# Attention and a 4-bit feed-forward on eight cores: keys loaded as ready-made fp32 stacks instead of stacked through HBM, and the feed-forward's products in plain fp32

## The chip, the cores and the metric

One Trainium2 chip, all eight cores, each with 4 of the 32 batches. A core has five engines: PE (TensorE, matrix products; PEld is its weight load), DVE (VectorE), ACT (ScalarE), POOL (GpSimd) and SP (SyncE), which here only issues transfers. The cores exchange nothing. The metric is the device time in microseconds of the slowest core.

## The reference, cut to what matters

Per batch: 100 query rows `x` of 256, 361 context rows of 256, 16 heads of 16.

```
q = layernorm(x)                                  # per row
scores = einsum(q_heads, ctx_heads) + mask        # no 1/sqrt(d); the mask given is zero
weights = softmax(scores)                         # over the 361 keys
ctx_out = einsum(weights, ctx_heads)              # keys and values are the same tensor
x = x + relu(ctx_out @ wo_w.T + wo_b)
# feed-forward: every operand rounded to 4 bits (E2M1) by blocks of 16, with a scale max|block| / 6
h = silu(fp4(layernorm(x)) @ fp4(w_gate).T) * (fp4(layernorm(x)) @ fp4(w_up).T)     # 704 wide
x = x + fp4(h) @ fp4(w_down).T
```

## The kernel before, in words

Every engine has a list of instructions in an order written out by hand, and semaphores between the lists. What stands late in a list waits for all that stands before it.

**Scores.** They need more than one fp16 product. Keys and queries are each split in an fp16 high part and an fp16 rest, and three products (high by high, rest by high, high by rest) are made as one, by stacking the parts on 96 partitions: 3 blocks of 32 (a pair of heads has 32 rows). `key_stack` and `query_stack` hold these stacks for three batches at a time. A 97th partition carries ones (keys) and minus the row maximum (queries), so that the second pass of scores comes out of PE already shifted.

**Two passes.** `max_scores(b, h)` makes the 100x361 scores of a head, and DVE reads the negated maximum (`read_max`, L759); 16 heads a batch. When a batch's 16 maxima are there, they are turned and sent by DMA to the 97th row. `scores(b, n)` then makes transposed scores, 12 units a batch, and ACT takes exponentials (`exponentials`, L546). `attend` multiplies by the values, `sum_rows`, `turn_reciprocals`, `normalize_att` and `project` finish the attention, and `middle` starts the second layernorm.

**How the stacks are filled.** A DMA brings `key_t` (128 partitions). ACT casts it to `k_hi` (L511), and POOL makes `k_lo` (L381). Queries are turned first, and then split by ACT (L532) and DVE (L752). All four parts are spilled to HBM and read back onto the stack's partitions, three reads for keys and three for queries a batch, all on SP's one queue (`spill_keys`, `stack_keys`, `spill_queries`, `stack_queries`). Batch 0's maxima don't use the stack: they are taken of the high parts alone, from `q_hi` and `k_hi` (L1211). Batch 1's first maximum (L1204, L1206) is the first to use it.

**Fillers.** Products of ones into an unread bank (`fill_turn_bank`, L1045, and one ahead of each maximum of batches 1 and 2, L1204) keep PE going.

**Feed-forward.** Weights go through a rounding chain in three pieces: maxima of blocks on DVE, scales and ratio on POOL, three ACT passes (L558, L561, L563), adding and subtracting a large number, and two parts (`w_parts`, L418) in fp32r. Each part is turned on PE and copied by ACT (L568). Activations go through the same chain by batch (x) and by half batch (h, 8 units of 352 columns). Products are three fp32r products each (`split_product`, L1141): high by high, high by low, low by high.

## Time and profile before

| | us |
|---|---|
| median of three runs (lowest, highest) | 139.75 (138.7, 140.15) |
| the profiled execution | 139.19 |
| its span, first to last instruction of the slowest core (core 5) | 137.1 |
| spans of the eight cores | 133.7 to 137.1 |
| PE, DVE, ACT, POOL busy, share of the span | 80%, 69%, 53%, 52% |

2.1 us of the profiled time lie outside the span. A busy share is a mean over very different stretches: the page's slices of the span show idle stretches of DVE around 31 to 38 us and a nearly full DVE from 100 us on. A row of the timeline is one instruction or a run of equal ones: start, length, engine, line, operands. A row of the chain of waits has start, length and what the time went to.

### The profile page before, as it was taken

Reading aid. Unit: us, or ns where it says so; the run is one execution under the profiler, and the core shown is the slowest. Engines: PE = TensorE matmul, PEld = TensorE weight load, DVE = VectorE, ACT = ScalarE, POOL = GpSimd, SP = SyncE. Lnnn points to the kernel's source line nnn. Section 1 sums busy time; section 2 is a strip of 40 time slices with the busy share of each in tenths; the row PEclk is TensorE's granted clock in tenths of the full one; section 3 lists DMA queues with packets and bytes.
Section 4 is the critical chain, followed back from the end, with each engine's and each line's share of the span. In section 5 each row is a group of like instructions: output and inputs, shape, how many; then the busy total and the mean of one; then the engine's idle time right before and its main releaser. Section 6 shows DMA issues by size and latency. Waiting matters only on the chain.

```text
span 137.1 us, 2979 instructions; the slowest of 8 cores (133.7 to 137.1 us)
## 1 busy us (share of the span) xinstructions
PE 109.5 (80%) x1127; PEld 81.5 (59%) x1127; DVE 95.2 (69%) x208; ACT 73.2 (53%) x145; POOL 70.7 (52%) x85
## 2 busy tenths in 40 slices
PE   0002548994199999999998999999999989799981
PEld 0001212452067568788775676878888878798881
DVE  2415899930079806696589898358789998999921
ACT  3026809649007706774457899785863356645310
POOL 3030994992004999009672212006958769999400
PEclk9999999999856999999999999999999999999999
DMA  2999689999934997459340000000000000001011
GB/s 57 265 296 322 221 99 234 211 149 216 178 91 67 259 174 271 130 124 191 56 123 5 0 0 5 1 5 0 7 0 0 5 0 5 0 0 33 28 33 35
DMA packets 11999, 13.35 MB, mean 97 GB/s; under 512 B 4104, under 2 KB 10448, under 8 KB 11984
## 3 DMA queue, kind: packets, MB, share of 16 engines
q1 hardware_dynamic: 11984, 13.14, 41.6%
q8 instruction: 10, 0.16, 0.5%
q14 instruction: 5, 0.04, 0.1%
HBM read 10.40 MB, written 2.71 MB: 96 GB/s over the span
## 4 chain that ended last, share of the span: by engine, by line
PE 44%; DMA 21%; DVE 13%; issue 6%; ACT 5%; POOL 5%; SPq 4%; ACTq 0%; POOLq 0%; DVEq 0%
PE psum L1141 9%; DMA key_t<-in_keys_t 7%; DMA query_rows<-q_lo 6%; PE psum L1237 6%; PE psum L1045 5%; PE psum L1204 5%; PE psum L1206 5%; PE psum L1133 5%; DMA key_stack<-key_rows 4%; DMA key_rows<-k_hi 3%; PE psum L1081 3%; PE psum L1110 3%; DVE w_raw L808 2%; PE psum L1089 2%; DVE w_g L814 2%
## 5 line engine op out<-in xcount | busy, mean ns | idle before, releaser
L759 DVE TENSOR_REDUCE neg_max<-psum 100x1 f32<-100x361 f32 x64 | 30.3, 522 | 14.0 <-PE psum L1206 13.8
L546 ACT ACTIVATE probs<-psum 128x400 f32<-128x400 f32 (+1 forms) x48 | 22.8, 507 | 15.2 <-PE psum L1237 15.0
L1045 PE MATMUL psum<-ones 128*128 128x361 f16 x74 | 17.6, 351 | 1.4 <-ACT wd_lo L568 0.8
L418 POOL TENSOR_TENSOR w_part_hi<-w_g,w_top 128x1536 fp32r<-128x1536 f32 (+1 forms) x3 | 8.2, 2738 | 18.1 <-DVE w_g L802 18.1
L1206 PE MATMUL psum<-key_stack,query_stack 96*100 96x361 f16 x48 | 16.7, 355 | 0.4 <-DVE neg_max L759 0.3
L1204 PE MATMUL psum<-ones 128*100 128x361 f16 x32 | 11.9, 373 | 4.9 <-DMA key_stack<-key_rows 4.9
L1237 PE MATMUL psum<-query_stack,key_stack 97*128 97x200 f16 (+1 forms) x96 | 15.0, 258 | 0.4 <-ACT probs L546 0.2
L1045 PEld LDWEIGHTS psum<-ones 128*128 128x128 f16 x74 | 7.8, 108 | 8.1 <-issue 4.6
L1237 PEld LDWEIGHTS psum<-query_stack,key_stack 97*128 97x128 f16 (+1 forms) x96 | 9.0, 113 | 4.3 <-ACT probs L546 1.3
L1141 PE MATMUL psum<-wgu_hi,x_hi 128*100 128x352 f32 x32 | 10.8, 338 | 0.0
L1211 PE MATMUL psum<-k_hi,q_hi 32*100 32x361 f16 x16 | 7.3, 531 | 4.3 <-DVE neg_max L759 2.5
L1133 PE MATMUL psum<-probs,val_ones 128*17 128x100 f32 (+1 forms) x384 | 10.6, 251 | 0.0
L1141 PE MATMUL psum<-wgu_lo,x_hi 128*100 128x352 f32 x32 | 10.3, 323 | 0.0
L1141 PE MATMUL psum<-wgu_hi,x_lo 128*100 128x352 f32 x32 | 10.3, 323 | 0.0
L1052 PE MATMUL psum<-ident,mask_sum 100*1 100x100 f32 x1 | 0.3, 322 | 11.2 <-ACT w_g L597 11.2
L385 POOL TENSOR_TENSOR w_raw<-w_raw,w_inv 128x1536 f32<-128x1536 f32 (+1 forms) x3 | 8.2, 2732 | 1.7 <-DVE w_inv L788 1.7
L426 POOL TENSOR_TENSOR x_ratio<-x_val,x_inv 100x256 f32<-100x256 f32 x4 | 2.5, 622 | 12.5 <-DVE x_inv L834 12.5
L1204 PEld LDWEIGHTS psum<-ones 128*100 128x100 f16 x32 | 4.5, 142 | 6.9 <-DMA key_stack<-key_rows 5.3
L1133 PEld LDWEIGHTS psum<-probs,val_ones 128*17 128x17 f32 (+1 forms) x384 | 7.8, 97 | 1.5 <-issue 0.6
L418 POOL TENSOR_TENSOR w_part_lo<-w_g,w_scale 128x1536 fp32r<-128x1536 f32 (+1 forms) x3 | 8.2, 2736 | 0.0
L1206 PEld LDWEIGHTS psum<-key_stack,query_stack 96*100 96x100 f16 x48 | 6.6, 138 | 2.2 <-DVE neg_max L759 1.0
L435 POOL TENSOR_TENSOR w_g<-w_g,h_scale 100x352 f32<-100x352 f32 x8 | 6.5, 811 | 2.7 <-DVE w_g L814 2.7
(110 smaller groups left out, 278.5 us busy)
## 6 DMA issues: line engine op xcount, KB each, us to landing
key_stack<-key_rows SPq DMA_DIRECT2D x12, 180.5 KB, 5.7
val_ones<-in_values SPq DMA_DIRECT2D x4, 408.0 KB, 4.1
key_t<-in_keys_t SPq DMA_DIRECT2D x4, 361.0 KB, 10.0
query_stack<-query_rows SPq DMA_DIRECT2D x12, 100.0 KB, 4.7
w_raw<-in_w_gate SPq DMA_DIRECT2D x1, 768.0 KB, 9.9
w_raw<-in_w_up SPq DMA_DIRECT2D x1, 768.0 KB, 11.9
key_rows<-k_hi SPq DMA_DIRECT2D x4, 180.5 KB, 5.6
key_rows<-k_lo SPq DMA_DIRECT2D x4, 180.5 KB, 7.1
```

Source lines behind the costliest of these rows:

```text
L385: nc.gpsimd.tensor_tensor(by_block(w_raw[i][:, :]), by_block(w_raw[i][:, :]), per_block(w_inv[i][:, :], P, w_n[i]), ALU.mult).then_inc(s[" ...
L418: nc.gpsimd.tensor_tensor(by_block(w_part[k][:, 0:w_n[i]]), by_block(w_g[i][:, :]), per_block((w_top, w_low)[k][i][:, :], P, w_n[i]), ALU. ...
L435: nc.gpsimd.tensor_tensor(by_block(deq[k][i][:, :]), by_block(grid[k][i][:, :]), per_block(scale[k][i][:, :], S, widths[k]), ALU.mult).the ...
L546: nc.scalar.activation(probs[kt][0:rows, j, :, :].rearrange("p g q -> p (g q)"), psum[0:rows, SCORE + n % 2, 0:GS * S], ACT.Exp).then_inc( ...
L759: nc.vector.tensor_reduce(neg_max[b % 2][:, h:h + 1], psum[0:S, MAXB + (H * b + h) % MAX_BANKS, 0:L], AX.X, ALU.max, negate=True).then_inc ...
L1045: nc.tensor.matmul(psum[:, TURN, 0:cols], ones[:, 0:P], ones[:, 0:cols], start=True, stop=True)
L1133: last = nc.tensor.matmul(att_bank[PAIR * j:PAIR * j + VW, g * S:(g + 1) * S], val_ones[b][0:rows, kt, h * VW:(h + 1) * VW], probs[kt][0:r ...
L1141: product = nc.tensor.matmul(dst, lhs(l, k), rhs(r, k), start=(first and i == 0), stop=(last and i == len(terms) - 1))
L1204: nc.tensor.matmul(dst, ones[:, 0:S], ones[:, 0:L], start=True, stop=True)
L1206: last = nc.tensor.matmul(dst, query_stack[0:SPLIT_ROWS, b % STACKS, a, c, :], key_stack[0:SPLIT_ROWS, b % STACKS, a, :], start=True, stop ...
L1211: last = nc.tensor.matmul(dst, q_hi[0][rows, half, c, :], k_hi[0][rows, half, :], start=True, stop=not masked)
L1237: last = nc.tensor.matmul(dst, key_stack[0:used, b % STACKS, a, n0:n0 + rows], query_stack[0:used, b % STACKS, a, :, :].rearrange("p c q - ...
```

## The change

1. The host lays the keys out as fp32 stacks: each of the three blocks of 32 partitions holds the same keys, so a batch's keys are 1083 KB in place of 361. They come in two halves of four pairs (`load_keys(b, k)`), into two slots (`key_3`). ACT casts all 96 partitions straight into `key_stack` (`high_keys`), and POOL (in one case of eight DVE) takes the difference on the first block in place (`low_keys`, 32 partitions by 1444).
2. Queries are normalised, then split while they still have their rows on partitions (`high_queries` on ACT, `low_queries` on POOL), and the three parts are turned together by PE with an fp16 identity. ACT copies the result into `query_stack` twice, with a head mask (`mask_queries`).
3. All spills and stack reads through HBM are gone. Batch 0's maxima use the stack as well.
4. `x` and the mask come in the host's layout and in two row shares, 96 and 4; batch 0's `x` comes first.
5. The feed-forward's operands stay fp32, with one fp32 product in place of three fp32r ones. Silu is made of tanh on ACT and two DVE operations. The copies of low parts (`low_x`, `low_h`, `w_parts`' second) are gone; `invert` now has a DVE multiplication ahead of the reciprocal, and POOL's scale is off that chain. The two extra ACT passes on the weights are one DVE operation (`w_magic`).
6. Two banks for maxima in place of three, six `probs` tiles in place of three, other banks for gate, up, h and down, other orders on all engines, and other fillers: 25 ones products stand at PE's very start.

```diff
-            def spill(src, dst, done):
-            def stack(src, dst, r, done):
+            def load_keys(b, k):
+                if b >= KEY_SLOTS:
+                    sp.wait_ge(k_low[b - KEY_SLOTS][k], 1)
+                pairs = slice(k * JS, (k + 1) * JS)
+                sp.dma_start(key_3[b % KEY_SLOTS][0:ROWS3, pairs, :], keys_t[b][:, pairs, :]).then_inc(key_loaded[b][k], 16)
+            def load_mask():
+                for rows in SHARES:
+                    sp.dma_start(mask_t[rows, :, :], mask[rows]).then_inc(mask_loaded, 16)
...
+            def low_keys(b, k):
+                pool.wait_ge(s["k_high"], 2 * b + k + 1)
+                pairs = slice(k * JS, (k + 1) * JS)
+                low = key_stack[0:PAIR, b % STACKS, pairs, :]
+                nc.gpsimd.tensor_tensor(low, key_3[b % KEY_SLOTS][0:PAIR, pairs, :], low, ALU.subtract).then_inc(k_low[b][k], 1)
+            def low_queries(b):
...
+                nc.gpsimd.tensor_tensor(parts[:, :, 1, :], q_norm[b % 2][:, :].rearrange("s (a d) -> s a d", d=PAIR), parts[:, :, 0, :],
+                                        ALU.subtract).then_inc(s["q_low"], 1)
...
+            def high_keys(b, k):
...
+                nc.scalar.copy(key_stack[0:ROWS3, b % STACKS, pairs, :], key_3[b % KEY_SLOTS][0:ROWS3, pairs, :]).then_inc(s["k_high"], 1)
+            def mask_queries(b, k):
+                act.wait_ge(s["q_turned"], 2 * b + k + 1)
...
+                for c in range(2):
+                    nc.scalar.activation(query_stack[0:ROWS3, b % STACKS, k * JS:(k + 1) * JS, c, :], q_turn.rearrange("p (a q) -> p a q", a=JS),
+                                         ACT.Copy, scale=head_mask[0:ROWS3, c:c + 1]).then_inc(s["q_masked"], 1)
...
-                nc.scalar.activation(silu[u % slots["h"]][:, :], gate[u % len(SETS)], ACT.Silu).then_inc(s["silu_ready"], 1)
+                nc.scalar.activation(tanh[u % slots["h"]][:, :], gate[u], ACT.Tanh, scale=0.5).then_inc(s["tanh_ready"], 1)
...
+            def invert_of(inv_ap, amax_ap, name, n):
+                dve.wait_ge(s[f"{name}_amaxed"], n)
+                nc.vector.tensor_scalar(inv_ap, amax_ap, RAISED / 6.0, RAISED * TINY, ALU.mult, ALU.min).then_inc(s[f"{name}_raised"], 1)
+                dve.wait_ge(s[f"{name}_raised"], n)
+                nc.vector.reciprocal(inv_ap, inv_ap).then_inc(s[f"{name}_inverted"], 1)
+            def w_magic(i):
+                dve.wait_ge(s["w_abs"], i + 1)
+                nc.vector.tensor_scalar(w_g[i][:, :], w_g[i][:, :], LEAST, None, ALU.max).then_inc(s["w_magic"], 1)
+            def gated(u):
...
+                nc.vector.scalar_tensor_tensor(silu[i][:, :], tanh[i][:, :], 1.0, gate[u], ALU.add, ALU.mult).then_inc(s["h_gated"], 1)
...
-                terms = [(l, r, k) for k in steps for l, r in ((0, 0), (0, 1), (1, 0))]
...
+                for k in range(HALVES):
+                    last = nc.tensor.matmul(dst[u], x_t[b % slots["x"]][:, k, :], wgu[:, k, cols], start=(k == 0), stop=(k == HALVES - 1))
...
+                for k, (_, rows) in enumerate(PART_TILES):
+                    last = nc.tensor.matmul(down_bank[b], h_t[u % slots["h"]][0:rows, k, :], wd[0:rows, part * PT + k, :],
+                                            start=(part == 0 and k == 0), stop=(part == PARTS - 1 and k == PT - 1))
```

**POOL, from the first key work to the first weight piece done.** Before (`k_lo` is the keys' low part; the number behind a name is its buffer; `w_raw0` is w_gate):

```order
L381 TENSOR_TENSOR k_lo0<-key_t0,k_hi0 128x722
L381 TENSOR_TENSOR k_lo1<-key_t1,k_hi1 128x722
L385 TENSOR_TENSOR w_raw0<-w_raw0,w_inv0 128x1536
L391 TENSOR_SCALAR w_scale1<-w_scale1 128x96
L393 TENSOR_SCALAR w_inv1<-w_scale1 128x96
L385 TENSOR_TENSOR w_raw1<-w_raw1,w_inv1 128x1536
L404 TENSOR_TENSOR w_raw0<-w_raw0,w_g0 128x1536
```

POOL in the changed kernel, the same stretch (L309 is `low_keys`, L314 `low_queries`):

```order
L309 TENSOR_TENSOR key_stack<-key_3_0,key_stack 32x1444
L328 TENSOR_SCALAR w_scale0<-w_scale0 128x96
L319 TENSOR_TENSOR w_raw0<-w_raw0,w_inv0 128x1536
L314 TENSOR_TENSOR q_parts1<-q_norm1,q_parts1 100x8x32
L314 TENSOR_TENSOR q_parts0<-q_norm0,q_parts0 100x8x32
L309 TENSOR_TENSOR key_stack<-key_3_1,key_stack 32x1444 x2
L309 TENSOR_TENSOR key_stack<-key_3_0,key_stack 32x1444
L324 TENSOR_TENSOR w_raw0<-w_raw0,w_g0 128x1536
```

Seven long key instructions of 1444 elements stand on POOL where four of 722 stood, and between batch 0's and batch 1's stands a weight piece.

**DVE, in batch 0's maxima and up to batch 1's first.** Before (L759 is `read_max`, L784 `w_maxima`, L788 and L789 `w_invert`, L752 the queries' low part):

```order
L759 TENSOR_REDUCE neg_max<-psum 100x1
L784 TENSOR_REDUCE w_scale<-w_raw 128x96
L759 TENSOR_REDUCE neg_max<-psum 100x1 x6
L788 RECIPROCAL w_inv<-w_inv 128x96
L789 TENSOR_SCALAR w_top<-w_scale 128x96
L759 TENSOR_REDUCE neg_max<-psum 100x1 x6
L784 TENSOR_REDUCE w_scale<-w_raw 128x88
L752 SCALAR_TENSOR_TENSOR q_lo<-psum,head_mask,q_hi 128x2x100 x2
L759 TENSOR_REDUCE neg_max<-psum 100x1 x2
```

DVE in the changed kernel (L683 is `read_max`, L712 and L714 `invert_of`, L725 `w_magic`):

```order
L664 SCALAR_TENSOR_TENSOR q_shift<-q_moment,q_rstd 100x3
L683 TENSOR_REDUCE neg_max<-psum 100x1 x10
L707 TENSOR_REDUCE w_scale<-w_raw 128x96
L683 TENSOR_REDUCE neg_max<-psum 100x1 x2
L712 TENSOR_SCALAR w_inv<-w_scale 128x96
L714 RECIPROCAL w_inv<-w_inv 128x96
L725 TENSOR_SCALAR w_g<-w_g 128x1536
L683 TENSOR_REDUCE neg_max<-psum 100x1 x2
```

The shift for batches 1 to 3, a whole-row `w_magic` and the multiplication of `invert_of` now stand between the maxima; the queries' low part has left DVE.

## Rows read from the trace of the kernel before

**Rows 1.** The page: two engines' slices of the span, the granted clock, and the transfer rate.
```profile
PE   0002548994199999999998999999999989799981
DVE  2415899930079806696589898358789998999921
PEclk9999999999856999999999999999999999999999
GB/s 57 265 296 322 221 99 234 211 149 216 178 91 67 259 174 271 130 124 191 56 123 5 0 0 5 1 5 0 7 0 0 5 0 5 0 0 33 28 33 35
```

**Rows 2.** Chain of waits: start us, us, what; the start, and PE's later pieces.
```profile
22.18 7.74 DMA query_rows<-q_lo
...
31.17 6.08 DMA key_stack<-key_rows
37.30 0.54 PE psum L1204
...
47.26 3.24 PE psum L1045 x20
...
66.10 1.73 PE psum L1110 x8
...
94.44 1.93 PE psum L1141 x12
...
128.91 2.36 PE psum L1141 x18
```

**Rows 3.** Timeline of ACT: start us, us, line; the idle time and its end in brackets.
```profile
9.59 1.41 ACT L597 ACTIVATE w_g<-mask_t 100x1444 f32<-100x1444 f32 x1 [7.59 <-DMA mask_t<-in_mask]
...
78.96 1.38 ACT L558 ACTIVATE w_g<-w_raw 128x1408 f32<-128x1408 f32 x1
80.37 1.47 ACT L561 ACTIVATE w_g<-w_g,minus_least 128x1408 f32<-128x1408 f32 x1
81.88 1.47 ACT L563 ACTIVATE w_g<-w_g,least 128x1408 f32<-128x1408 f32 x1
...
92.23 0.90 ACT L546 ACTIVATE probs<-psum 128x400 f32<-128x400 f32 x2 [0.27 <-PE psum L1237]
...
96.58 0.90 ACT L546 ACTIVATE probs<-psum 105x400 f32<-105x400 f32 x2 [1.07 <-PE psum L1237]
97.50 1.28 ACT L587 ACT_TABLE_LOAD   x1
```

**Rows 4.** Timeline of PE and DVE in batch 0's maxima.
```profile
14.39 0.81 PE L1211 MATMUL psum<-k_hi,q_hi 32*100 32x361 f16 x2 [1.83 <-ACT q_hi L532]
...
18.36 1.74 DVE L784 TENSOR_REDUCE w_scale<-w_raw 128x96 f32<-128x1536 f32 x1
20.02 2.72 DVE L759 TENSOR_REDUCE neg_max<-psum 100x1 f32<-100x361 f32 x6
22.66 0.73 DVE L788 RECIPROCAL w_inv<-w_inv 128x96 f32<-128x96 f32 x1
```

**Rows 5.** Timeline: DVE instructions beside POOL's, twice the same operation w_top.
```profile
14.83 3.06 POOL L381 TENSOR_TENSOR k_lo<-key_t,k_hi 128x722 f16<-128x722 f32 x2
15.61 0.83 DVE L789 TENSOR_SCALAR w_top<-w_scale 128x96 int32<-128x96 int32 x1
23.32 0.14 DVE L789 TENSOR_SCALAR w_top<-w_scale 128x96 int32<-128x96 int32 x1
70.28 2.59 POOL L385 TENSOR_TENSOR w_raw<-w_raw,w_inv 128x1408 f32<-128x1408 f32 x1
70.35 2.54 DVE L739 SCALAR_TENSOR_TENSOR f_shift<-f_moment,f_rstd 100x1 f32<-100x1 f32 x1 [0.31 <-POOL f_rstd L368]
```

**Rows 6.** Groups by line: shapes, count, busy us, mean ns, idle before.
```profile
L1204 PE MATMUL psum<-ones 128*100 128x361 f16 x32 | 11.9, 373 | 4.9 <-DMA key_stack<-key_rows 4.9
L404 POOL TENSOR_TENSOR w_raw<-w_raw,w_g 128x1536 f32<-128x1536 f32 x2 | 6.9, 3435 | 0.0
L802 DVE TENSOR_TENSOR w_g<-w_g,w_raw 128x1536 f32<-128x1536 f32 x2 | 3.5, 1748 | 0.0
L568 ACT CAST wgu_hi<-psum 128x512 fp32r<-128x512 f32 x4 | 2.4, 592 | 1.6 <-PE psum L1081 1.5
L568 ACT CAST wgu_hi<-psum 128x192 fp32r<-128x192 f32 x4 | 1.3, 318 | 5.0 <-PE psum L1081 5.0
```

More of the change, by code:

```diff
@@ new lines, in _ @@
+            mask_queries(1, 0)
+            normalize_queries(3)
+            high_keys(2, 0)
+            high_queries(3)
+            mask_queries(1, 1)
+            turned_max(0)
+            mask_queries(2, 0)
+            mask_queries(2, 1)
+            high_keys(2, 1)
+            for n in range(0, 8):
+                exponentials(0, n)
+            turned_max(1)
+            for n in range(8, 12):
+                exponentials(0, n)
+            high_keys(3, 0)
+            copy_att(0)
@@ L639, in _ @@
+            mask_queries(3, 0)
+            w_copy(0, 0)
+            for n in range(0, 2):
+                exponentials(1, n)
+            w_abs(1)
+            mask_queries(3, 1)
             for n in range(2, 4):
                 exponentials(1, n)
-            w_copy(0, 7)
-            for n in range(4, 10):
-                exponentials(1, n)
+            high_keys(3, 1)
+            exponentials(1, 4)
+            w_copy(0, 1)
+            exponentials(1, 5)
+            turned_max(2)
+            exponentials(1, 6)
@@ L951, in _ @@
-            w_grid(2)
             invert("x", 1)
@@ new lines, in attend_and_feed @@
+                turn_reciprocals(0, after=("weights", 0))
+                for n in range(2, 4):
+                    scores(1, n)
+                for h in range(12, 14):
+                    max_scores(2, h)
+                project(0, after=("reciprocals", 0))
+                for h in range(14, 16):
+                    max_scores(2, h)
+                scores(1, 4)
+                fill(1)
+                scores(1, 5)
+                attend(1, 0)
+                turn_weights(0, 1, after=("projection", 0))
@@ L1360, in attend_and_feed @@
-                for h in range(11, 14):
-                    max_scores(3, h)
-                project(1, after=("reciprocals", 1))
-                max_scores(3, 14)
-                turn_x(0, after=("maxima", 2))
-                attend(2, 0)
-                max_scores(3, 15)
-                turn_weights(1, 4, after=("projection", 1))
+                for h in range(9, 11):
+                    max_scores(3, h)
+                for n in range(4, 6):
+                    scores(2, n)
+                turn_weights(1, 0, after=("weights", 3))
@@ L1480 @@
     out = nc.dram_tensor("out", (B, S, D), F32, kind="ExternalOutput").ap()
[L1482 to L1484 removed]
+    xattn_ffn(nc, *args, out)
     r = run_bass_kernel_spmd(nc, maps, core_ids=list(range(CORES)))
```

1260 lines of the change are left out of this document (582 added, 678 removed).

## The prediction

> **What bounds the kernel now.** I read the slices first. PE and DVE both fall to 1 and 0 around 31 to 38 us, and PE's clock is granted at a lower share right after it (digits 8, 5, 6) [rows 1]. The chain of waits says why: 7.74 us are a spill of queries and 6.08 us a read of the key stack, and batch 1's first maximum starts at 37.30 when that has landed [rows 2]. The first maximum of all starts at 14.39 [rows 4], the last exponential ends at 97.48 [rows 3], and the span ends at 137.1. So there are four marks, and I move each: first maximum (14.4), batch 1's first maximum (37.3), last exponential done (97.5), end (137.1). In the last stretch both PE and DVE are at 8 or 9 in every slice but the last [rows 1].
>
> **Mark 1, first maximum: 14.4 to 13.0.** Only 100 KB of x and 564 KB of mask stand ahead of the first keys. Before, ACT's pass over the mask started at 9.59, on its DMA, issued at 1.19, with 400 KB of x ahead [rows 3]. Bounds: the rate of the second slice, 265 GB/s, gives 664 KB in 2.5 us after some 2.5 us of start, so 5; and as slow as before is 9.6. I take 7.2, the middle. The Trainium skill (DMA: Bandwidth & Descriptors, "Why a DMA increments its semaphore by 16 and not by 1") says that the number of DMA engines is the largest up to 16 that divides the slowest dimension, so 100 rows use 10 and the new share of 96 uses 16. By that rule the mask would be down near 5.5 us and the sum 1.7 us lower; no row here shows how many engines a transfer uses.
>
> Then, on ACT: mask 1.4 and its accumulator (8.8), two masked copies of 400 columns at 0.45, as exponentials of 400 columns have (9.7), the cast of 96x1444 at 1.4, as the mask's 1444 columns have (11.1) [rows 3]. DVE's difference over 1444 elements is about 1.65 by 1.75 for 1536 [rows 6] (12.75), and PE starts (13.0).
>
> **Mark 2, batch 1's first maximum: 37.3 to 32.0.** Nothing goes through HBM, and what is left is DVE's list: 16 reads at 2.72/6 = 0.45 (7.2), two weight maxima at 1.7 (3.4), two reciprocals at 0.7 with a short multiplication at 0.14 (1.7), the shift (0.2), and w_magic over 1536 elements: 1.75 at most, as a two-input operation has, and hardly under half of it; I take 1.0 [rows 4 to 6]. Sum 13.5, so 26.5 without a wait. Against it stand waits that rows 5 show: w_top took 0.83 while POOL worked on keys and 0.14 else, and a shift of one column took 2.54 while a POOL instruction of 2.59, begun 0.07 earlier, ran. A DVE instruction with two SBUF inputs, or a tensor_scalar, starts when POOL's long one ends. POOL now has low_keys of 1444: 2 x 1.53 = 3.1 each [rows 5], and weight passes of 2.6 to 3.4 [rows 5, 6]. Laying DVE's list beside POOL's in that stretch, the first invert meets low_keys(0,1) (0.5), the second meets low_keys(1,1) (3.0) and w_magic meets low_keys(2,0) (2.0 to 2.4): 5.5. That gives 32.0. POOL's own list isn't late: low_keys(1,0) ends near 25. Data isn't either: up to the second half of batch 1's keys 3.9 MB must come, 15.5 us at the 265 to 322 GB/s of rows 1.
>
> **Mark 3, last exponential: 97.5 to 82.9.** First exponential: after 16 more reads (7.2) and the turn of the maxima, 39.5. From there I take ACT's list as the bound: 48 exponentials at 0.45 (21.6) [rows 3]; two casts of keys at 1.4 (2.8); four masked copies (1.8); three copies of att (1.4, 400 columns again); eight copies of turned weights, 4 x 0.59 + 4 x 0.32 (3.6) [rows 6]; two w_abs (2.9), of which the two further passes (1.47 each) are gone [rows 3]; a dozen short ones, at 0.2 to 0.6 (3.3 as an estimate from the 0.32 for 192 columns). Sum 37.4: 76.9. To it 6.0 of stalls: w_grid(1) and the first f_shift each meet a long POOL instruction (3.0 and 2.5), DVE then frees no bank, and with two banks PE stands still before its next maximum and with it the scores behind it; 0.5 for a project, 1.73 long [rows 2]. 82.9. Removed in this stretch, and part of why PE isn't the bound: 32 ones products at 0.15 (4.9; 0.373 in rows 6 is latency, the rate is 361 columns at 2.4 GHz), the run of 20 (3.24) [rows 2], 24 ahead of turned weights, of which few come back; and the half clock after the idle stretch.
>
> **The end: 137.1 to 127.7.** Before, 39.6 us follow on the last exponential. PE is the fuller engine there. One fp32 product of 256 columns is two records, 8 records in 1.73, so 0.43; for 352 columns 0.595. A unit of gate and up has four: 2.38, for 12 fp32r products at 1.93 [rows 2]. Eight units now stand behind the last exponential where seven stood: 19.0 - 13.5 = +5.5. Down: 6 x 0.43 = 2.6 a batch for 2.36 [rows 2], +1.0. Half of the last weight piece's turns and their ones go: -1.3. Sum 44.8 after 82.9. DVE isn't worse off: a unit loses low_h and gains gated and a short multiplication (about +0.3 x 8), x loses low_x and a scale (about -0.5 x 4). The table load of 1.28 in front of silu [rows 3] goes if tanh shares a table with the exponential; PE had other work then, so I count nothing.
>
> Outside the span 2.1 stay: **129.8** against the profiled 139.19. The median shown is 0.4% above that execution, so I predict **130.0**. Within 1% is about what a measurement can't tell from no change.
>
> **The rivals.**
> - *POOL doesn't hold DVE up* (0.2). If the orders dodge the meetings, 5.5 and 6.0 fall away: 118.5, or about 122 if half of them stay. For it: the meetings depend on tenths of a microsecond. Against: rows 5 have two in places where the list was also written by hand.
> - *Keys are three times as large and come late* (0.15). high_keys(2,0) stands on ACT ahead of mask_queries(1,1), on which batch 1's second half and batch 0's turned maxima wait. It needs 5.6 MB. At 290 GB/s they are there near 21.5, at the 200 of the poorer slices of rows 1 near 30, where ACT wants them at 24. That costs 6 to 8: 136 to 138. For it: eight cores pull at once. Against: packets grow from 2888 to 5776 bytes, and the HBM writes are gone.
> - *POOL's low keys become the bound: slower* (0.1). Nobody has run a 32-partition pass of 1444 with fp16 input and output in place; rows 5 give 2.1 ns an element for fp32 and fp16 in, fp16 out. Batch 2's first half ends POOL's fourth such pass near 31, and read there at 39. If a pass costs more than 5 us rather than 3.1, the four push past it, and the three after it add theirs: at 6.2 us about +12, 142.
> - *DVE bounds the feed-forward* (0.1). DVE is at 9 nearly throughout there [rows 1], and gated, value_h and the multiplications meet more of POOL's short instructions: +4 to +6, 134 to 136.
> - *The mask lands by 5.5* (0.1). Then every mark is 1.7 earlier, first maximum 11.3, and the time 128.3, as long as DVE's list binds from there. For it: the rate of 265 GB/s would allow 5. Against: the row of before is at 9.6. This is the rule of the skill's DMA page above, as a time.
> - *The forecast* (0.35), 126 to 134.
>
> *That the change does not do what it says* would need spills left over; the order of transfers has none.
>
> **Range and chances.** The range reaches over the quick rival and the late keys: 119 to 138; outside lie the POOL rival and a tail of the first. The forecast's own range is 126 to 134. Faster by over 1% (under 138.3): forecast, first rival, early mask, DVE rival and half of the late keys, 0.82. Within 1%: 0.08. Slower: 0.10.
>
> **What the changed profile would show.** Batch 1's first maximum at 29 to 34 with PE's releaser DVE or POOL, no key_rows queue, no lower clock at 37 to 44. DVE rows of w_magic, w_grid, invert of 2 to 3 us beside POOL's (if all are short, the first rival). low_keys near 3.1. ACT busy at 9 from 40 to 80. Gate and up at 2.4 a unit. The forecast is wrong if ACT waits for key_3's DMA, if low_keys is over 5, or if what follows on the last exponential is under 40 or over 49.

## The result: slower by 4%

The changed kernel takes 145.13 us (median of 4 runs, 144.42 to 145.99) beside 139.95 for the kernel before in the same runs. The ratio is 1.041, 95% interval 1.031 to 1.052: slower, where 130.0 and "faster" had been forecast. The profiled execution took 145.0 us, 143.2 of them its span.

Ratios and intervals, here and below, compare only executions in the faster of two states that eight-core kernels show here, while medians of times take in all; where "no interval" stands, no ratio is given (in the faster state were one of four executions of d3_attend, and one of seven, at 136.43 us, of the kernel before beside g1_banks and g2_nofill).

The page of the slowest core, as in [rows 1]: two engines' slices, the granted clock, the transfer rate.

```profile
PE   6954999841999999995999959997999998975992
DVE  4006699899799988798536975307867999999411
PEclk9998569997589999999559985569999999999999
GB/s 58 206 255 303 238 293 289 254 134 7 33 339 268 113 0 0 5 1 5 0 0 5 1 0 5 0 0 5 2 0 0 0 0 7 2 0 29 29 33 33
```

A slice is 3.6 us. PE still has two low slices at 29 to 36 (4, 1), and its clock is at a lower share in four places, near 16, 38, 71 and 90, where [rows 1] have one. The groups, with their columns as in [rows 6]:

```profile
L683 DVE TENSOR_REDUCE neg_max<-psum 100x1 f32<-100x361 f32 x64 | 31.4, 525 | 5.8 <-PE psum L1081 4.6
L481 ACT ACTIVATE probs<-psum 128x400 f32<-128x400 f32 (+1 forms) x48 | 22.3, 504 | 16.3 <-PE psum L1104 15.8
L309 POOL TENSOR_TENSOR key_stack<-key,key_stack 32x1444 f16<-32x1444 f32 x7 | 20.3, 2916 | 3.1 <-ACT key_stack L436 3.1
L436 ACT CAST key_stack<-key 96x1444 f16<-96x1444 f32 x8 | 11.2, 1396 | 5.4 <-DMA key<-in_keys_t 5.3
```

POOL's low keys take 2.92 us each (forecast 3.1) and ACT's casts 1.40 (forecast 1.4), but ACT waits 15.8 us for PE's scores: it isn't the bound.

All eight cores of the profiled executions, median (lowest to highest), in us. Maxima are told by DVE's read, some 0.6 us behind PE's matmul. "Between, behind" is the stretch from the first to the last exponential, and the one behind the last; the clock is the granted mean of 65 to 95 us.

| kernel | first max read | batch 1's first | first exp. | last exp. done | between, behind | clock 65-95: median (lowest) |
|---|---|---|---|---|---|---|
| before | 16.4 | 36.5 (34.9-38.2) | 40.2 | 95.9 (94.1-97.5) | 55.8, 39.5 | 1.00 (1.00) |
| changed | 14.5 | 33.1 (32.1-34.6) | 41.9 | 93.6 (89.7-97.7) | 51.4, 46.2 | 0.86 (0.72) |
| c1_fill | 14.6 | 33.7 (32.9-34.4) | 41.8 | 90.4 (89.3-93.3) | 48.6, 45.5 | 1.00 (1.00) |
| c2_low | 14.9 | 29.0 (27.5-33.3) | 37.3 | 85.0 (82.7-92.4) | 46.7, 45.5 | 0.94 (0.83) |
| c3_split | 14.7 | 29.7 (27.9-30.4) | 37.6 | 91.8 (88.9-94.7) | 54.1, 45.5 | 0.83 (0.77) |
| e3_silu | 14.3 | 32.9 (32.2-34.6) | 41.1 | 89.7 (88.7-91.0) | 48.6, 43.4 | 1.00 (1.00) |
| f1_all | 14.3 | 28.7 (27.7-30.3) | 38.5 | 85.3 (84.4-86.8) | 46.9, 43.4 | 1.00 (1.00) |
| g2_nofill | 14.2 | 28.6 (27.6-31.7) | 36.4 | 85.2 (84.2-88.2) | 48.8, 42.2 | 1.00 (0.91) |

The row of c2_low is an execution of 139.65 us, 4 us over its quickest; its core 6, on which ACT waited for keys until 31.0, sets the upper ends.

Two things differ most from the forecast: the last exponential (82.9 forecast), and the wide spread between cores, which goes with their clocks. The stretch behind the last exponential has grown about as forecast (44.8), though for another cause.

### The profile page after: what moved, and what is told of

It reads as the page before. It is cut to its first block, busy times and chain, and to the rows that moved or that the text cites. A ratio compares the mean times of both kernels' runs of the same rounds, so it can differ in the third digit from the quotient of the medians.

```text
span 143.2 us, 2770 instructions; the slowest of 8 cores (136.5 to 143.2 us)
## 1 busy us (share of the span) xinstructions
PE 121.6 (85%) x1052; PEld 76.6 (54%) x1052; DVE 101.6 (71%) x204; ACT 73.1 (51%) x142; POOL 79.4 (55%) x80
## 4 chain that ended last, share of the span: by engine, by line
PE 42%; DVE 30%; DMA 13%; issue 5%; SPq 5%; ACT 2%; POOL 1%; DVEq 0%; POOLq 0%; ACTq 0%
DMA w_raw<-in_w_up 13%; PE psum L1081 8%; PE psum L1024 6%; PE psum L1104 6%; PE psum L1002 4%; PE psum L1067 4%; PE psum L1033 4%; DVE w_raw L735 3%; DVE neg_max L683 3%; DVE x_ratio L735 3%; PE psum L982 3%; DVE w_g L729 3%; PE psum L944 3%; DVE w_g L740 2%; DVE h_scale L747 2%
## 5 line engine op out<-in xcount | busy, mean ns | idle before, releaser
L683 DVE TENSOR_REDUCE neg_max<-psum 100x1 f32<-100x361 f32 x64 | 31.4, 525 | 5.8 <-PE psum L1081 4.6
L481 ACT ACTIVATE probs<-psum 128x400 f32<-128x400 f32 (+1 forms) x48 | 22.3, 504 | 16.3 <-PE psum L1104 15.8
L944 PE MATMUL psum<-ones 128*128 128x361 f16 x99 | 28.4, 391 | 2.1 <-POOL eps L286 1.4
L309 POOL TENSOR_TENSOR key_stack<-key,key_stack 32x1444 f16<-32x1444 f32 x7 | 20.3, 2916 | 3.1 <-ACT key_stack L436 3.1
L1033 PE MATMUL psum<-wgu,x_t 128*100 128x352 f32 x64 | 20.9, 462 | 1.3 <-DVE w_raw L754 0.7
L1081 PEld LDWEIGHTS psum<-key_stack,query_stack 96*100 96x100 f16 x64 | 8.4, 138 | 18.7 <-DVE neg_max L683 14.7
L1033 PEld LDWEIGHTS psum<-wgu,x_t 128*100 128x100 f32 x64 | 10.0, 166 | 7.8 <-ACT x_t L510 1.1
L436 ACT CAST key_stack<-key 96x1444 f16<-96x1444 f32 x8 | 11.2, 1396 | 5.4 <-DMA key<-in_keys_t 5.3
L1067 PE MATMUL psum<-wd,key 128*100 128x256 f32 (+1 forms) x48 | 11.4, 382 | 2.2 <-DVE y_out L766 2.2
L324 POOL TENSOR_TENSOR w_raw<-w_raw,w_g 128x1536 f32<-128x1536 f32 (+1 forms) x3 | 10.0, 3345 | 4.1 <-DVE w_g L725 4.1
L333 POOL TENSOR_TENSOR w_raw<-w_g,w_scale 128x1536 f32<-128x1536 f32 (+1 forms) x3 | 8.2, 2733 | 6.3 <-DVE w_g L729 6.3
L467 ACT ACTIVATE query_stack<-psum,head_mask 96x400 f16<-96x400 f32 x16 | 8.6, 585 | 2.7 <-PE psum L959 2.7
L1002 PE MATMUL psum<-wo_t,att_raw 128*100 128x256 f32 x32 | 8.4, 407 | 0.2 <-DVE att_raw L696 0.2
```

Of the source, the lines that this page charges most:

```text
L309: nc.gpsimd.tensor_tensor(low, key_3[b % KEY_SLOTS][0:PAIR, pairs, :], low, ALU.subtract).then_inc(k_low[b][k], 1)
L324: nc.gpsimd.tensor_tensor(w_raw[i][:, :], w_raw[i][:, :], w_g[i][:, :], ALU.add).then_inc(s["w_rounded"], 1)
L436: nc.scalar.copy(key_stack[0:ROWS3, b % STACKS, pairs, :], key_3[b % KEY_SLOTS][0:ROWS3, pairs, :]).then_inc(s["k_high"], 1)
L481: nc.scalar.activation(probs[(KT * b + kt) % PROBS][0:rows, j, :, :].rearrange("p g q -> p (g q)"), psum[0:rows, SCORE + n % SCORE_BANKS, ...
L683: nc.vector.tensor_reduce(neg_max[b % 2][:, h:h + 1], psum[0:S, MAXB + (H * b + h) % MAX_BANKS, 0:L], AX.X, ALU.max, negate=True).then_inc ...
L944: nc.tensor.matmul(psum[:, SPARE, 0:L], ones[:, 0:P], ones[:, 0:L], start=True, stop=True)
```

## Where the time goes in the changed kernel

DVE on core 1, at the turn to batch 1 (start us, us, line; idle time before it in brackets):

```profile
29.05 1.99 DVE L712 TENSOR_SCALAR w_inv<-w_scale 128x96 f32<-128x96 f32 x1
31.08 0.75 DVE L714 RECIPROCAL w_inv<-w_inv 128x96 f32<-128x96 f32 x1
31.75 2.92 DVE L725 TENSOR_SCALAR w_g<-w_g 128x1536 f32<-128x1536 f32 x1
34.59 0.96 DVE L683 TENSOR_REDUCE neg_max<-psum 100x1 f32<-100x361 f32 x2
```

POOL and PE beside it:

```profile
28.06 5.79 POOL L309 TENSOR_TENSOR key_stack<-key,key_stack 32x1444 f16<-32x1444 f32 x2
...
35.16 0.54 PE L1081 MATMUL psum<-key_stack,query_stack 96*100 96x361 f16 x1 [3.19 <-DVE neg_max L683]
```

The first tensor_scalar ends when POOL's first low-key pass does (31.0), w_magic 0.8 us after the second (33.85), which is about its own work: w_magic on w_down, 8% narrower and beside nothing, took 0.89. PE's next maximum waits 3.19 us for its bank. The Trainium skill (SBUF — State Buffer, "SBUF: two separate sides") says that VectorE and GpSimd share a port pair as an exclusive lock, held for a whole instruction, against a VectorE instruction with two SBUF inputs or in a 2-port perf mode. These rows, of tensor_scalar passes, agree with such a lock (1.99 and 2.92 us); which mode they run in no row shows.

What PE's clock does after such a wait, in windows of core 1 (window, then its length and the busy time of PE, PEld, DVE, ACT and POOL with counts, granted clock, DMA share, GB/s):

```profile
30.00:35.00 5.00, 0.56 (x4) 0.13 (x2) 4.97 (x4) 1.43 (x3) 4.10 (x3) 0.89 0.07 25
35.00:40.00 5.00, 4.81 (x21) 2.53 (x22) 4.13 (x10) 2.52 (x6) 3.16 (x1) 0.50 0.23 62
...
65.00:70.00 5.00, 3.91 (x51) 3.14 (x52) 3.42 (x7) 2.44 (x6) 4.02 (x4) 0.80 0.01 3
70.00:75.00 5.00, 5.00 (x50) 3.83 (x50) 2.37 (x6) 2.48 (x5) 2.59 (x2) 0.52 0.00 0
80.00:85.00 5.00, 3.42 (x50) 2.35 (x48) 4.79 (x5) 2.54 (x7) 3.17 (x1) 1.00 0.00 0
85.00:90.00 5.00, 5.00 (x53) 3.97 (x52) 2.01 (x5) 1.72 (x4) 2.74 (x4) 0.51 0.01 3
90.00:95.00 5.00, 5.00 (x73) 3.69 (x72) 1.33 (x4) 2.54 (x7) 2.08 (x3) 0.50 0.00 0
```

The clock falls from the upper level (2.4 GHz, 1.00) to the lower (1.2 GHz, 0.50) where PE was idle shortly before: for 3.19 us from 32.0, 1.59 from 64.5 and 1.58 from 83.1. The first fall comes near 33.9, still in the wait, the second near 68 and the third near 85, when PE works again. With PE fully busy at half rate, DVE and ACT are busy for 1.3 to 2.5 of 5 us: PE is then the bound. On core 0 the stalls at 62 and 78 are as long (1.59, 1.58) and the clock stays at 1.00 there. Its last exponential is done at 89.7 instead of 97.7; 2.4 of these 8.0 us it was ahead at its first exponential, the other 5.6 lie between. Which core loses changes from execution to execution (core 1's mean clock was 0.892 in this one and 0.946 in the one of 145.99 us); what decides it no run shows. The time is that of the slowest of eight.

## The experiments

**First four: one cause each.** They start from the changed kernel. Fillers where TensorE stands still:

```diff
+                fill(4)
                 turn_max(0, after=("queries", 3))
-                fill(1)
+                fill(14)
...
+                fill(8)
                 max_scores(3, 3)
...
+                fill(8)
                 turn_weights(1, 3, after=("projection", 1))
```

> The changed kernel with 34 more fillers on TensorE, where it stood still in the trace: 4 ahead of turning batch 0's maxima and 14 behind it, 8 ahead of maximum 3 of batch 3, 8 ahead of the last turning of w_up. Theory A (the lost time is clock: TensorE stands still behind a maximum's bank, and the clock granted after that is the lower one): the granted clock of 65 to 100 us rises from 0.76 to 0.91 on most cores to 0.95 or more on all, the slowest core's last exponential comes at about 91 instead of 97.7, and the kernel takes 137 to 140 us, about as before the change. Theory B (the waits of VectorE behind GpSimd cost by themselves, the clock is by the way): the waits of 3.2 and 1.6 us stay, the time stays at 143 to 146 us. Theory C (the start: batch 1's x and the mask's flag come late): no change, as this edit leaves the start alone.

Ratio 0.9965 (0.989 to 1.004), from 1.041. Theory A holds: every core has 1.00 from 65 to 95 us (the table), and the last exponential on core 1 is done at 90.8. PE's waits behind DVE are still there; fillers run in them. The 4.5% between the two ratios, some 6 us, were clock. The slowest core of this execution is another case. On core 4 the loads came late: DVE waited for w_up until 29.73, ACT for batch 2's keys until 32.24. Its chain runs from w_up's transfer over 22 fillers (4.7 us), the first exponential came at 44.6 (median 41.8), and its span of 138.7 sets the 140.58.

GpSimd's low keys of batches 1 to 3 on 16 columns (the other low keys are left out):

```diff
-                nc.gpsimd.tensor_tensor(low, key_3[b % KEY_SLOTS][0:PAIR, pairs, :], low, ALU.subtract)
+                cols = slice(0, 16) if b else slice(0, L)
+                nc.gpsimd.tensor_tensor(low[:, :, cols], key_3[b % KEY_SLOTS][0:PAIR, pairs, cols], low[:, :, cols], ALU.subtract)
```

> The changed kernel with GpSimd's subtractions for the low keys of batches 1 to 3 cut to 16 of 361 columns (the low keys beyond those columns are left out), so five passes of 2.9 us become five of about 0.2: 13.5 us less on GpSimd, and VectorE meets none of them. Theory B (VectorE stands behind GpSimd's long subtractions, and TensorE behind VectorE with two banks): waits of 3.2 us at 32 and of 1.6 us at 64 go, the last exponential comes 5 to 7 us earlier on every core, and with the clock kept as well 10 us earlier on the slowest: 134 to 137 us. Theory A alone: TensorE's stalls go too and so does the lower clock, 137 to 140 us. Rival D (no such coupling; the stage is bound by TensorE's and ScalarE's own lists): 143 us or more.

Ratio 0.963 (0.950 to 0.976). Six passes fell to 0.3 to 0.4 us each (the expectation said five and 0.2). Batch 1's first maximum comes at 29.0 instead of 33.1, 14.1 us behind the first maximum: the 13.5 of DVE's list in the prediction. Without the meetings with low keys the last exponential is at 85.0, though the clock of 65 to 95 us was 0.94. The interval is wide.

Each low-key pass in four pieces:

```diff
+                for j in range(JS):
+                    one = slice(k * JS + j, k * JS + j + 1)
+                    low = key_stack[0:PAIR, b % STACKS, one, :]
+                    last = nc.gpsimd.tensor_tensor(low, key_3[b % KEY_SLOTS][0:PAIR, one, :], low, ALU.subtract)
+                last.then_inc(k_low[b][k], 1)
```

> The changed kernel with each of GpSimd's subtractions for the low keys cut into four, one pair of heads in each (0.73 us instead of 2.9, the same work). Theory B with the wait ending at the end of the GpSimd instruction that VectorE meets: VectorE's passes beside it take at most 0.9 us more instead of 2.9, the stall at 32 falls from 3.2 to under 1.5 us, the one at 64 goes, and the kernel takes 137 to 141 us. If VectorE has to stand behind the whole row of them (each new piece takes the port again at once): no change, 144 to 146 us. Added cost of 18 more GpSimd instructions: about 1 us on its list.

Ratio 1.010 (1.003 to 1.017), from 1.041. Batch 1's first maximum at 29.7, as if the low keys weren't there. w_magic took 0.90 beside the pieces instead of 2.92. But now GpSimd is the one that waits, and its list is full from 25 to 65 us:

```profile
L312 POOL TENSOR_TENSOR key_stack<-key,key_stack 32x361 f16<-32x361 f32 x28 | 27.9, 1024 | 0.0
```

28 pieces cost 27.9 us where 7 passes cost 20.3. w_gate's dequantisation then ends at 47.0, and PE waits 1.3 us for it; at the last maximum's read (71.2; 72.9 in c1_fill) 1.7 of the 4 us are left, and the clock still falls (0.83).

The start, other orders on DVE (and low_keys(0, 1) ahead of q_deviations(1) on POOL):

```diff
-            query_moments(1)
             flag_mask()
-            query_moments(2)
             low_keys(0, 0)
+            query_moments(1)
+            query_moments(2)
             query_moments(3)
```

> The changed kernel with VectorE's list in another order at the start: the mask's flag and the low keys of the first half of batch 0 ahead of the moments of queries 1 to 3, and on GpSimd the low keys of the second half ahead of those deviations. Theory C (the first maximum waited for batch 1's x, in whose way the flag stood): first maximum at 13.4 to 14 instead of 15.5 on the core that was slowest, batch 1's first maximum 1 to 2 us earlier, and the time 1 to 2 us less: 143 to 144 us. Rival: batch 1's queries come late instead, since their deviations now stand behind 2.9 us of low keys, and the gain is lost by batch 1's first maximum: 145 us.

Ratio 1.021 (1.004 to 1.037). Theory C is not borne out: the first maximum is read at 14.9 (14.1 to 15.5; median of the changed kernel 14.5), batch 1's at 33.7. PE made the first maximum at 12.7 to 14.0, median 13.4 (13.0 to 15.2, median 14.1, in the changed kernel), but the moved moments now stood ahead of its read (on core 0 until 15.0). Whether the ratio's gain is real can't be told from its width.

**Next four: do they add up, and which engine binds?**

> The run with more fillers (c1_fill) and the run with the other order at the start (c4_start) in one kernel. If their causes are two and add up: first maximum at 14 to 15 on every core, clock 0.96 and up, 0.5 to 1 us less than c1_fill's 140.3 with the kernel before at 141.5: a ratio of 0.985 to 0.995. If the start is bound by when the keys land, not by the order: 0.995 to 1.0, the same as c1_fill.

c1_fill and c4_start together: 140.2 us beside 139.24 (no interval), last exponential at 89.9. The start gave nothing that shows.

> As d1_fillstart, with the low keys' subtractions cut into four as well (c3_split). c3_split had batch 1's first maximum 4.4 us earlier (30.2 against 34.6 on core 1) and gave it back by the last maximum (72.3 against 76 to 77). Theory B: with the clock kept the two add up, the last exponential at 87 to 88, ratio 0.97 to 0.985. Theory E (behind batch 1's maxima TensorE's own list is the bound and GpSimd's list is now full from 25 to 65 us, so an earlier start isn't carried through): ratio 0.985 to 1.0, last exponential at 88.5 to 90.

All three: ratio 1.011 (1.003 to 1.020). Last exponential at 89.2: the early 4 us don't reach it. It says no more than that something behind batch 1's maxima binds.

c1_fill with half of attend's products left out, and with half of the fp32 gate and up products left out:

```diff
-                for g in range(GS):
+                for g in range(0, GS, GS - 1):
...
-                for k in range(HALVES):
-                    last = nc.tensor.matmul(dst[u], x_t[b % slots["x"]][:, k, :], wgu[:, k, cols], start=(k == 0), stop=(k == HALVES - 1))
+                last = nc.tensor.matmul(dst[u], x_t[b % slots["x"]][:, 0, :], wgu[:, 0, cols], start=True, stop=True)
```

> c1_fill with eight of the sixteen value products of each piece of attend left out (4.8 to 5 us of TensorE's work, 12 times 0.4, between the first exponential and the last; nothing less on ScalarE, VectorE or GpSimd). Theory E (TensorE's list is the bound from the first exponential to the last, not ScalarE's as the prediction took it): the stretch from the first exponential to the last, 48.6 us in c1_fill, falls by 3 to 5 us, and the time by as much. The prediction's step (ScalarE's list, 37.4 us, is the bound): it falls by less than 1 us.

142.18 us in the profiled execution and 145.0 to 146.0 in three more, beside 139.24 (no interval). On core 2, where the clock held, 48.3 us lie between the exponentials instead of 48.6, with 4.8 us less for PE to do: Theory E falls for this stretch, by this one core. On the other cores the mean clock was 0.915 to 0.95, though every filler was there. So PE had less to do and a lower clock, and even the quickest execution took 2 us more than c1_fill's median of 140.3.

> c1_fill with the second of the two fp32 matmuls of each gate and up product left out (16 times 0.6 = 9.6 us of TensorE's work). If TensorE bounds the stretch behind the last exponential (45.5 us), it falls by 6 to 9 us. If VectorE does (9.8 of 10 busy from 105 to 125): by 1 to 3 us, what lies ahead of the first h passes. I take something between, 3 to 5 us: TensorE bounds it up to about 110, VectorE behind that.

Ratio 0.998 (0.992 to 1.004). Behind the last exponential 44.2 us at best instead of 45.4. 9.6 us less of fp32 products gave about 1 (the forecast of 3 to 5 missed): PE's products do not bound the feed-forward.

**What binds between the last maximum and the last exponential.** Of the 42 us from 42 to 84, c1_fill's chain of waits has 22 to 25 on PE, 13 to 18 on DVE and 3 on ACT, over the eight cores. On core 1 (start us, us, what) it meets these DVE passes; w_g L729 is w_grid, x_ratio L735 the rounding of x, and f_shift belongs to the second layernorm:

```profile
60.49 3.74 DVE w_g L729
...
69.85 1.40 DVE f_shift L664
...
76.65 3.41 DVE x_ratio L735
...
82.59 1.48 DVE w_g L729
84.07 3.04 DVE f_shift L664
```

and POOL in the same places:

```profile
59.70 2.92 POOL L309 TENSOR_TENSOR key_stack<-key,key_stack 32x1444 f16<-32x1444 f32 x1
...
68.65 2.59 POOL L319 TENSOR_TENSOR w_raw<-w_raw,w_inv 128x1408 f32<-128x1408 f32 x1
...
76.59 3.18 POOL L324 TENSOR_TENSOR w_raw<-w_raw,w_g 128x1408 f32<-128x1408 f32 x1 [2.10 <-DVE w_g L725]
...
84.50 2.59 POOL L333 TENSOR_TENSOR w_raw<-w_g,w_scale 128x1408 f32<-128x1408 f32 x1
```

A shift of one column takes 3.04 us (0.15 beside nothing), and the rounding of x 3.41 (0.4). Hence theory F, and for the end theory H; w_down's three passes were cut like this, with `w_round` and `w_dequantize` alike:

```diff
+            def pieces_of(i):
+                n = 4 if i == 2 else 1
+                return [(w_n[i] // n * k, w_n[i] // n * (k + 1)) for k in range(n)]
...
+                for c, e in pieces_of(i):
+                    last = nc.gpsimd.tensor_tensor(by_block(w_raw[i][:, c:e]), by_block(w_raw[i][:, c:e]),
+                                                   per_block(w_inv[i][:, c // QB:e // QB], P, e - c), ALU.mult)
```

> d2_fillsplit (fillers, start, all low keys in four pieces) with GpSimd's three passes over w_down (ratio, round, dequantize) cut into four pieces too. Theory F (c1_fill's chain from the last maxima to the last exponential stands in VectorE's short passes behind GpSimd's long ones: x's rounding 3.41 at 76.65, w_grid(2) 1.48, f_shift(1) 3.04 at 84.07, f_shift(0) 1.40 at 69.85; beside nothing they would take 0.4, 1.5, 0.05 and 0.05): with pieces of 0.7 to 0.9 us each of them waits at most one piece, the last exponential comes 3 to 5 us earlier than in d2_fillsplit (87.7 to 90.9), ratio 0.975 to 0.985. Rival G (TensorE's own order is the bound there, as attend and projection follow each other on it): no change, ratio 1.00 to 1.01.

Ratio 1.004 (0.998 to 1.010), last exponential at 88.4: the forecast 3 to 5 us did not come.

> d1_fillstart (fillers, start) with only those GpSimd passes cut into four that the chain met after 60 us: the last low keys and the three over w_down. Theory F: f_shift(0), x's rounding, f_shift(1) and the grid of w_up wait at most 0.9 us each, together 6 to 7 us less waiting, of which 3 to 5 us reach the last exponential (d1_fillstart: 88.5 to 91.2, forecast here 85 to 87.5), ratio 0.97 to 0.98. Rival G: the same as d1_fillstart. Batch 1's first maximum stays at 32 to 34.5 by both.

Ratio 1.010 (1.003 to 1.018), no gain. Its chain on core 7 shows two reasons:

```profile
67.56 2.67 DVE f_shift L679
...
78.39 1.23 PE psum L959 x8
```

The waits at 76 and 84 have gone from it. But the shift at 67 stood behind all four pieces of the ratio pass (3.01 us for the four), and the eight fillers that had hidden a stall at 78 stood on the chain, now that there was no stall. From 70.7 to 86.7 this chain is on PE almost throughout. And on seven of eight cores the clock fell at 70 to 80 behind the longer wait.

The silu by ScalarE's own function in place of tanh and a DVE pass:

```diff
-                nc.scalar.activation(tanh[u % slots["h"]][:, :], gate[u], ACT.Tanh, scale=0.5).then_inc(s["tanh_ready"], 1)
+                nc.scalar.activation(tanh[u % slots["h"]][:, :], gate[u], ACT.Silu).then_inc(s["tanh_ready"], 1)
...
-                nc.vector.scalar_tensor_tensor(silu[i][:, :], tanh[i][:, :], 1.0, gate[u], ALU.add, ALU.mult).then_inc(s["h_gated"], 1)
...
-                nc.vector.scalar_tensor_tensor(val["h"][i][:, :], silu[i][:, :], 0.5, up[u], ALU.mult, ALU.mult).then_inc(s["h_valued"], 1)
+                nc.vector.scalar_tensor_tensor(val["h"][i][:, :], tanh[i][:, :], 1.0, up[u], ALU.mult, ALU.mult).then_inc(s["h_valued"], 1)
```

> d1_fillstart with the gate's silu taken by ScalarE's Silu again, in place of tanh and a pass of VectorE: eight passes of 0.5 us less on VectorE, one table load more on ScalarE (1.28 us). d4_ffnhalf took 9.6 us of TensorE's work away and left the stretch behind the last exponential at 44.4 to 45.4 us instead of 45.5, so VectorE's list bounds it (theory H): 3 to 4 us less there, 41.5 to 42.5 us, and ratio 0.98 to 0.99. If what bounds it is the latency from engine to engine of each unit's round: 0 to 1 us less. If the table load lands on the path: 1.3 us of it is given back.

Ratio 0.994 (0.989 to 1.000). Behind the last exponential 43.4 instead of 45.4 or 45.5 us: 2 us of the 4 that DVE no longer works. Theory H holds, at half the size.

> e2_wsplit and e3_silu in one. If F and H both hold and add up: 6 to 9 us less than d1_fillstart, the last exponential at 85 to 87.5 and 41.5 to 42.5 us behind it, ratio 0.94 to 0.955, faster than both kernels. If they don't add up (TensorE, freed of two waits, becomes the bound with its fp32 products): 0.96 to 0.98.

Ratio 0.987 (0.977 to 0.997), last exponential at 89.8, as without the pieces.

**The waits one by one.** f1_all puts the fillers, the start, Silu and the pieces together, with the eight fillers at 78 dropped, the ratio pass whole again, and the shift moved to where DVE meets POOL in any case:

```diff
@@ GpSimd's list
             w_round(1)
+            f_deviations(0)
             low_keys(3, 1)
             w_dequantize(1)
             w_scale_of(2)
-            f_deviations(0)
@@ VectorE's list
+            f_shifts(0)
             w_grid(1)
```

> Fillers (without the eight that e2_wsplit's chain ran through at 78), the start, Silu on ScalarE, all low keys and w_down's round and dequantize in four pieces, and the first f deviation on GpSimd ahead of the last low keys, its shift ahead of w_grid(1), so that VectorE no longer meets w_down's ratio pass with it (1.4 to 2.8 us at 67 to 70). If both bound the stretch in turn (waits behind GpSimd and TensorE's list): last exponential at 84.5 to 87, 43.5 us behind it, ratio 0.955 to 0.97. If TensorE's list bounds it alone by now: 86.5 to 88, ratio 0.975 to 0.985.

132.6 us beside 138.07; ratio **0.962 (0.958 to 0.967)**: faster than both kernels. Last exponential at 85.3, clock 1.00 from 65 to 95 us on every core, slowest span 2.6 us above the fastest (6.7 in the changed kernel).

> As f1_all, with only the last low keys in pieces: batch 1's first maximum at 32 to 34 instead of 28 to 30. If the early gain is lost anyway (GpSimd's list full from 25 to 65 us): within 0.5% of f1_all. If it is carried through with the other waits gone: 1.5 to 3 us slower than f1_all, ratio 0.975 to 0.985.

Ratio 0.972 (0.966 to 0.978). The early meetings, cut into pieces, are worth 1%: with the later waits gone, part of the early 4 us now comes through. Only part: between the exponentials f1_all needs 46.9 us and f2_lastkeys 45.8, on every core. Each new piece lengthens GpSimd's list, and it is now on the chain: from 42 to 84 us POOL has 17.6 to 30.5 us of the chain on f1_all's eight cores, and under 0.3 on c1_fill's. No run shortens that list here, so that it bounds f1_all is read from the chain alone.

> As f1_all without the move of the first f deviation and shift. Theory F for that wait: f_shift(0) stands 1.4 to 2.8 us behind w_down's ratio pass at 67 to 70, TensorE stands still for 2 us, and some cores show a lower clock at 70 to 80: 1 to 2.5 us slower than f1_all. Rival: the 2 us are made up by the slack behind it, the same time.

Ratio 0.980 (0.973 to 0.986): one shift of one column (with its pass on GpSimd), in a better place, is worth 1.8%. Between the exponentials it is 48.5 us without the move and 46.9 with it.

> e3_silu with the second matmul of each fp32 gate and up product left out (9.6 us less on TensorE). Alone the half product gave 0 to 1 us behind the last exponential, and Silu 2 us (45.5 to 43.4). If the two engines stand near each other there (VectorE first, TensorE 2 us behind it): both together give 5 to 7 us, a stretch of 38.5 to 40.5 us and ratio 0.955 to 0.97. If the bound is each unit's round from engine to engine: 42 to 43 us, ratio 0.985 to 0.99.

Ratio 1.001 (0.992 to 1.009). Half the products gives 42.4 us at best behind the last exponential instead of 43.4, and 44.1 on the median core, with a lower clock (0.58 to 0.78 at 110 to 115 on seven of eight cores). The 5 to 7 us of two engines near each other did not come, so the rival is the nearer one: each unit's round from engine to engine. c1_fill's chain is on DVE from 104 to 126.6 almost throughout, and then:

```profile
126.65 0.44 DVE y_out L766
127.09 0.14 issue
127.22 2.82 PE psum L1067 x12
130.04 0.02 issue
130.07 0.43 DVE y_out L766
130.50 0.14 issue
130.64 2.83 PE psum L1067 x12
133.46 0.02 issue
133.49 0.42 DVE y_out L766
```

Each batch's down product waits for the result before it, since all four have one bank. Two banks in turn:

```diff
-DOWN_BANKS = (3, 3, 3, 3)
+DOWN_BANKS = (3, 0, 3, 0)
...
-                down(1, 0, after=("down", 0))
+                down(1, 0, after=("x", 3))
...
-                down(2, 0, after=("down", 1))
+                down(2, 0, after=("down", 0))
...
-                down(3, 0, after=("down", 2))
+                down(3, 0, after=("down", 1))
```

> f1_all with down's sums in two banks in turn in place of one. c1_fill's chain ends with y_out 0.43, down 2.83, y_out 0.43, down 2.83, y_out 0.42, with 0.14 us of waking behind each result; with two banks the second down starts at the end of the first: 1.1 us less (twice 0.57), ratio about 0.954 beside f1_all's 0.962. If the last halves wait for the last h anyway and not for the bank: no change.

Behind the last exponential 42.2 instead of 43.4 us: the 1.1 us expected. In the time it doesn't show: 132.6 us, as f1_all, beside 138.85 (no interval).

> g1_banks without any filler added (25 less: 4 and 13 at batch 0's turned maxima, 8 ahead of maximum 3 of batch 3), so with exactly the changed kernel's own fillers. Theory A in its strict form (the lower clock follows TensorE's standing still behind a bank, and this kernel's stalls there are gone): clock 1.00 at 65 to 95 on every core as in f1_all, and 0 to 1.5 us less, since f1_all's chain runs through 14 fillers (2.15 us) at 31: ratio 0.945 to 0.955. If the fillers themselves, not the missing stalls, keep the clock: lower clocks at 30 to 45 and 65 to 90 again and 2 to 5 us more, ratio 0.97 to 0.99.

**132.1 us beside 138.85** (130.7 to 132.7, no interval), the lowest median here, though the executions of g1_banks (132.4 to 133.7) and f1_all (132.2 to 133.0) overlap with it. Six cores have 1.00 from 65 to 95 with no filler added; two, whose clock fell there, are 2 to 4 us behind the rest. So Theory A's strict form holds for most cores: with the long waits gone they keep the clock without added fillers. The first exponential comes 2.9 us earlier than in g1_banks (36.4 for 39.3), as those fillers stood on the chain; the last only 0.6 earlier (85.2 for 85.8). In the feed-forward, from 98 to 126 us, the chain now has 9.8 us on POOL, 6.6 to 8.2 on DVE and some 6 on PE (cores 0, 1 and 5): no engine alone bounds it.

## Why the prediction was wrong

- **First maximum, 13.0.** PE made it at 13.0 to 15.2, median 14.1, on core 1 at 14.93. "I take 7.2" for the mask came out near, in part by luck: ACT's pass over it began at 7.15 to 8.41, median 7.55. On three cores ACT did not wait for the mask at all; its own table load, normalisation and cast ended only at 7.2, work that the sum left out. So a mask at 5.5 could gain nothing, and on the other five ACT waited for its DMA until 7.5 or later. That refutes the early-mask rival as a time. By the Trainium skill (DMA: Bandwidth & Descriptors, "Why a DMA increments its semaphore by 16 and not by 1") a share of 96 rows uses 16 engines; how many it used no row shows. The term that failed is DVE's difference: on core 1 the cast was ready at 12.16, but it began at 13.26, as DVE had waited until 11.84 for batch 1's x, and the flag of the mask stood behind it.

```profile
11.84 0.43 DVE L653 BATCH_NORM_STATS2 q_stats<-x_in 100x6 f32<-100x256 f32 x1 [7.13 <-DMA x_in<-in_x]
...
12.40 0.22 DVE L779 TENSOR_REDUCE mask_any<-psum 1x1 f32<-1x100 f32 x1
...
13.26 1.62 DVE L677 TENSOR_TENSOR key_stack<-key,key_stack 32x1444 f16<-32x1444 f32 x1
```

  c4_start took that wait from PE's path (median 13.4), and lost it again ahead of the read.
- **Batch 1's first maximum, 32.0.** Read at 33.1, late by the first mark: from first read to first read 18.6 us, forecast 19.0. Both terms held, the list of 13.5 (14.1 in c2_low) and the waits of 5.5 (4.5), behind the very low-key passes that were named.
- **"From there I take ACT's list as the bound."** This is the step that failed. Its sum was sound (37.4; ACT is busy for 35.3 of c1_fill's 48.6 us on core 1), but ACT isn't the bound: in the changed kernel it waits 15.8 us for PE's scores. Nor was it PE's list (d3_attend). The stretch runs in turn over PE's order and over DVE's passes behind POOL. Two such waits were priced, at 3.0 and 2.5; in c1_fill they are 2.2 (w_grid(1) begins at 60.42, POOL's low keys end at 62.62) and 1.4. Two were missed, x's rounding at 76.65 and f_shift(1) at 84.07, 3.0 each. So the stretch is 48.6 us at full clock for the forecast's 43.4. With most of the late waits taken out it is 45.8 (f2_lastkeys).
- **No lower clock.** The forecast counted the old half-clock stretch as a gain, and said of two banks only that "PE stands still". It gave the stall no price in clock. That was 4.5% of the time, and it makes "slower" out of "level": c1_fill is level with the kernel before. What makes "level" out of "faster" are the other steps of this list.
- **The end, 44.8.** Measured 45.5 where the clock held, but the sum's mechanism was wrong. "Eight units... +5.5" took PE's fp32 products for the bound; half of them removed gave 1 us. A DVE pass a unit (2 us, by Silu) and the one bank of down (1.2) are among what it was. That the total came near is luck. The rival that DVE bounds the feed-forward (0.1) named the right engine.
- **The rivals.** One sign that the forecast named for being wrong did show: ACT waits for key_3's DMA, 5.3 us on core 1, 4.22 of them for batch 1's first half until 19.9 and 1.07 for batch 2's until 28.5. The keys three times as large were not what made this kernel slow, as batch 1's first maximum came at 29.0 in c2_low, with the same loads. But late loads are behind some slowest cores: core 4 of c1_fill above, and core 7 of e1_all, whose chain runs over the keys' transfer until 31.8. Low keys at 2.92 us are no bound, but the slow rival asked only for their length; what they did was to hold DVE up. "POOL doesn't hold DVE up" is what f1_all had to build in part, and it came to 132.6, not to 118.5 or 122.
- **The sum.** On the median core with the clock kept (c1_fill), last exponential 90.4 for 82.9: 1.7 from the start and batch 1, 0.6 up to the first exponential, 5.2 between the exponentials. Then 0.7 behind it, 1 to 2.5 between the median core and the slowest (2.5 in c1_fill, by late loads), and 6 of clock. The range (to 138) had no case with a new stall that takes the clock along.

## What to carry to other kernels

Lay the two-input and tensor_scalar passes of VectorE beside every long GpSimd pass up to the end, not just where the change is, and put short ones where a long one is met anyway or cut the long one: f3_nomove to f1_all gained 1.8% with one such move. The Trainium skill (Perfetto Trace Analysis, "Optimizing Scalar/DVE Operations") says of ScalarE and VectorE that breaking up instructions may help where they aren't saturated but cause bubbles on other engines. On GpSimd that holds here (f1_all), and c3_split shows its price: 28 pieces at 1.02 us for 7 passes at 2.92, on a list that then bounds. And price a stall of TensorE twice, once as the wait and once as what follows at half clock, on the slowest of all cores; a filler belongs only in a stall that is there.

## What was not expected of the hardware

- Leaving out work made the kernel slower, if anything: with 4.8 us less of TensorE's products (d3_attend) the clock of 65 to 95 us was 0.85 on the median core instead of 1.00, and the quickest execution took 142.2 us beside c1_fill's 140.3.
- The same stall of 1.59 us was followed by the lower clock on some cores and not on others of one execution (0.50 on core 1, 1.00 on core 0).
- Pieces don't always free VectorE. It slipped between pieces of low keys and of the rounding (1.15 for a pass of 0.4), but one shift stood 2.76 us behind all four pieces of a blockwise multiplication:

```profile
67.21 3.01 POOL L329 TENSOR_TENSOR w_raw<-w_raw,w_inv 128x352 f32<-128x352 f32 x4
...
67.48 2.76 DVE L679 SCALAR_TENSOR_TENSOR f_shift<-f_moment,f_rstd 100x1 f32<-100x1 f32 x1
```

  Why, no run here tells apart.
